# A decoder layer on eight cores: who issues the first weights, where the rows are normalised, and how many idle products run at the start

## The chip, the cores and the metric

The kernel runs on one Trainium2 chip, on 8 of its cores. Each core takes one of the 8 sequences of 128 rows and its own copy of all weights; the cores exchange nothing. The metric is the device time in microseconds (us) of the slowest core. Below, PE is TensorE, DVE VectorE, ACT ScalarE, POOL GpSimd and SP SyncE; a name with a q (SPq) is the engine's sequencer.

## The reference, cut to what matters

```python
def reference(x, ctx_4096, ...):
    x = x + ssm_block(_layernorm(x), ...)        # W_in, conv, silu, W_x, W_dt, scan, gate, W_out
    x = x + _L0_xattn_ref(_layernorm(x), ctx, ctx, Wq, Wk, Wv, Wd)   # 32 heads, 8 groups of keys
    x = x + _L0_ffn_ref(_layernorm(x), A_w, B_w, Wq_w, keys)         # 64 experts of rank 8, top 16
    return x

def ssm_block(h):                    # h: 128 rows x 512
    x, gate = split(h @ W_in.T)      # 2 x 1024 columns
    x = silu(conv_b + sum_j conv_w[:, j] * shifted(x, j))            # 4 taps
    ts, B, C = split(x @ W_x.T)      # 32 + 16 + 16 columns
    ts, B, C = rms(ts), rms(B), rms(C)
    dt = softplus(ts @ W_dt.T + b_dt);  A = -exp(A_log)
    state = state * exp(dt_t * A) + (dt_t * x_t) * B_t               # over 128 steps
    y = (sum_n state * C_t + x * D) * silu(gate)
    return y @ W_out.T
```

## The kernel before, in words

One program, written engine by engine; every engine runs its own list in the order in which it stands, and semaphores tie the lists together. All transfers are issued by SP, in one list, and land in the order of that list but for small overlaps.

The start of the program, which the change touches, goes like this.

- SP (L244 on) issues the rows x in two halves of 128 KB (L247, rows of 1 KB), the table `cst` of 88 KB (L248: A_log, the convolution's taps and bias, D), the x half of W_in in four transfers of 512 KB (L250, `w_x_in` into `w_big`, rows of 4 KB, each with its own semaphore `win_in[k]`), W_x (L251), W_dt (L252), the gate half of W_in in four (L254), the context (L255) and the first half of the key weights, 1 MB (L256). Then it waits for `ssm_ok`, writes the normalised B and C rows to memory (L259, `bc_rows`, 16 KB), issues a quarter of the key weights (L260, 512 KB), waits until `bc_rows` has landed, and reads it back spread over all partitions in eight transfers (L264, `bbc` for B and `cbc` for C, 256 KB each).
- DVE takes the statistics of x (L691, L693), then prepares A: it waits for `cst` and clips A_log (L696); then it writes the normalised rows `xn` (L678), waits for the turned rows and copies half of them (L683), and negates A after ACT's exponential (L702). After that come the taps of the convolution (L712).
- ACT loads its table (L446), computes 1/sqrt of the variance (L437, L439), the exponential of A (L450), copies the first half of the turned rows (L444), loads the Silu table (L452), and then alternates the first tap (L457) with Silu (L462) over the eight blocks c of 128 columns.
- PE first multiplies `ident` by `mask` WARM_UPS = 7 times into an unused bank (L1019), whose result nobody reads, turns the rows (L987, `turn_rows(0)`), and multiplies them by the eight blocks of W_in (L1013, `in_x`), four products each. In the trace each f32 product appears as two MATMUL records. Then W_x (L1050), mixed with the gate half (L1041), the means of squares (L1071) and W_dt (L1057).
- When the first `bbc` part has landed, DVE forms the first input of the scan (L777, `dbu_first`) and begins 32 scans (L788), each followed by a product with C (L799). The attention and the experts follow.

Of the kernel before, what the change touches and what calls it, by code (L numbers as in the profile page):

```python
# [20 lines left out]
SEQ, DM = 128, 512  # L21
# [22 lines left out]
UNIT = 2  # L44
UNITS = NC // UNIT
GATE_COPIES = (0, 2, 4, NC)
WARM_UPS = 7
WQ_SLOTS, WD_SLOTS, WD_HI_SLOTS = 4, 4, 3
DBU_SLOTS, CH_SLOTS = 3, 8
KEEP_WARM = 6  # L50
WIN_PER, WIN_DMAS = 2, NC // 2


def bass_decoder(nc, x, cst, w_x_in, w_gate, w_x, w_dt, ctx_t, w_k, w_v, w_out, w_q, w_d, w_a, w_b, w_r, keys, out):
    ctx = ExitStack()
    with ctx:
        def sb(name, shape, scope=ctx, dtype=F32):
            return scope.enter_context(nc.sbuf_tensor(name, shape, dtype))

        def sem(name):  # L60
            return ctx.enter_context(nc.semaphore(name))

        def sems(name, n):
            return [sem(f"{name}{k}") for k in range(n)]

        bank = [ctx.enter_context(nc.psum_tensor(f"bank{k}", [P, DM], F32))[:, :] for k in range(8)]
# [11 lines left out]
        win = w_big[:, :].rearrange("p (a c k d) -> p a c k d", a=2, c=NC, k=KT)  # L78
# [27 lines left out]
        ident = sb("ident", [P, P])  # L106
        mask = sb("mask", [P, P])
# [36 lines left out]
        with ExitStack() as sc:  # L144
# [30 lines left out]
        win_in, gate_in = sems("win_in", WIN_DMAS), sems("gate_in", WIN_DMAS)  # L175
# [8 lines left out]
        x_mv, ln_mv, ln_stat, ln_log, ln_rstd, mean_ok, xn_ok = (sem(n) for n in (  # L184
            "x_mv", "ln_mv", "ln_stat", "ln_log", "ln_rstd", "mean_ok", "xn_ok"))
# [58 lines left out]
        @block.sync  # L244
        def _(eng):
            for h, cols in enumerate(halves):
                eng.dma_start(xres[:, cols], x[:, cols]).then_inc(x_in[h], 16)  # L247
            eng.dma_start(cst_sb[:, :, :], cst).then_inc(cst_in, 16)  # L248
            for k in range(WIN_DMAS):
                eng.dma_start(win[:, 0, WIN_PER * k:WIN_PER * (k + 1)], w_x_in[k]).then_inc(win_in[k], 16)  # L250
            eng.dma_start(wx_sb[:, :, :], w_x).then_inc(wx_in, 16)  # L251
            eng.dma_start(wdt_sb[:, :], w_dt).then_inc(wdt_in, 16)  # L252
            for k in range(WIN_DMAS):
                eng.dma_start(win[:, 1, WIN_PER * k:WIN_PER * (k + 1)], w_gate[k]).then_inc(gate_in[k], 16)  # L254
            eng.dma_start(ctx_sb[:, :, :], ctx_t).then_inc(ctx_in, 16)  # L255
            eng.dma_start(wk_sb[:, 0:G // 2], w_k[0]).then_inc(wk_in[0], 16)  # L256

            eng.wait_ge(ssm_ok, 1)
            eng.dma_start(bc_dram, ssm[RDT:SSM, :]).then_inc(bc_out, 16)  # L259
            eng.dma_start(wk_sb[:, G // 2:3 * G // 4], w_k[1, :, 0:G // 4]).then_inc(wk_in[1], 16)  # L260
            eng.wait_ge(bc_out, 16)
            for is_c, j in ((0, 0), (0, 1), (0, 2), (1, 0), (0, 3), (1, 1), (1, 2), (1, 3)):
                tile, arrived, first = (cbc, c_in, NS) if is_c else (bbc, b_in, 0)
                eng.dma_start(tile[:, PART * j:PART * (j + 1), :],  # L264
                              bc_dram[None, first + PART * j:first + PART * (j + 1), :].broadcast_to([P, PART, SEQ])
                              ).then_inc(arrived[j], 16)
            eng.dma_start(wk_sb[:, 3 * G // 4:G], w_k[1, :, G // 4:]).then_inc(wk_in[2], 16)
            eng.dma_start(wo_sb[:, :, :], w_out).then_inc(wo_in, 16)

            eng.wait_ge(g_full, NC)  # L270
            eng.dma_start(wd_sb[:, 0], w_d[0]).then_inc(wd_in[0], 16)
            eng.dma_start(wq_sb[:, 0], w_q[0]).then_inc(wq_in[0], 16)
            eng.dma_start(wv_sb[:, :, :], w_v).then_inc(wv_in, 16)
            for g in range(1, WQ_SLOTS):
                if g == WQ_SLOTS - 1:

                    eng.wait_ge(dt_ok, UNITS)
                eng.dma_start(wq_sb[:, g], w_q[g]).then_inc(wq_in[g], 16)
                eng.dma_start(wd_sb[:, g], w_d[g]).then_inc(wd_in[g], 16)

            eng.wait_ge(o_full, 1)
            eng.dma_start(wr_sb, w_r).then_inc(wr_in, 16)
            eng.dma_start(keys_sb, keys).then_inc(keys_in, 16)
            eng.wait_ge(v_full, 2)
            eng.dma_start(experts[:, 0], w_a).then_inc(wa_in, 16)
            eng.dma_start(experts[:, 1], w_b).then_inc(wb_in, 16)
            for g in range(WQ_SLOTS, G):

                eng.wait_ge(q_full, g - WQ_SLOTS + 1)
                eng.dma_start(wq_sb[:, g % WQ_SLOTS], w_q[g]).then_inc(wq_in[g % WQ_SLOTS], 16)  # L290
                eng.wait_ge(wd_used, g - WD_SLOTS + 1)
                eng.dma_start(wd_sb[:, g % WD_SLOTS], w_d[g]).then_inc(wd_in[g % WD_SLOTS], 16)
            for k in range(2):
                eng.wait_ge(res_ok, k + 1)
                cols = slice(DM // 2 * k, DM // 2 * (k + 1))
                eng.dma_start(out[:, cols], res[:, cols]).then_inc(stored[k], 16)
            for k in range(2):
                eng.wait_ge(stored[k], 16)
# [132 lines left out]
        def _(eng):  # L431
            act = nc.scalar.activation

            def rstd_of(l):

                eng.wait_ge(ln_stat, l + 1)
                act(lnv[:, :], mv[:, 1:2], ACT.Ln, bias=eps_ln[:, :]).then_inc(ln_log, 1)  # L437
                eng.wait_ge(ln_log, l + 1)
                act(rstd[:, :], lnv[:, :], ACT.Exp, scale=-0.5).then_inc(ln_rstd, 1)  # L439

            def xt_copy(l):

                eng.wait_ge(xt_full, 2 * l + 1)
                act(xt[:, 0:2, :].rearrange("p k t -> p (k t)"), bank[0][:, 0:2 * SEQ], ACT.Copy).then_inc(xt_act, 1)  # L444

            nc.scalar.preload_act_table_set("natural_log_exp_and_others")  # L446
            eng.wait_ge(const_ok, 5)
            rstd_of(0)
            eng.wait_ge(al_ok, 1)
            act(na[:, :, :], na[:, :, :], ACT.Exp).then_inc(ea_ok, 1)  # L450
            xt_copy(0)
            nc.scalar.preload_act_table_set("silu_and_others")  # L452

            def first_tap(c):
# [211 lines left out]
        def _(eng):  # L666
# [8 lines left out]
            def normed():  # L675

                for cols in halves:
                    nc.vector.tensor_scalar(xn[:, cols], xres[:, cols], mv[:, 0:1], rstd[:, :], ALU.subtract,  # L678
                                            ALU.mult).then_inc(xn_ok, 1)

            def xt_copy(l):
                eng.wait_ge(xt_full, 2 * l + 2)
                nc.vector.tensor_copy(xt[:, 2:4, :].rearrange("p k t -> p (k t)"),  # L683
                                      bank[1][:, 0:2 * SEQ]).then_inc(xt_dve, 1)
# [4 lines left out]
            for h, cols in enumerate(halves):  # L689
# [2 lines left out]
            eng.wait_ge(x_mv, 2)  # L692
            nc.vector.bn_aggr(mv[:, :], x_stats[:, :, :]).then_inc(ln_stat, 1)  # L693

            eng.wait_ge(cst_in, 16)
            nc.vector.tensor_scalar(na[:, :, :], cst_sb[:, :, 0:NS], A_LOG_MAX, None,  # L696
                                    ALU.min).then_inc(al_ok, 1)
            eng.wait_ge(ln_rstd, 1)
            normed()
            xt_copy(0)  # L700
            eng.wait_ge(ea_ok, 1)
            nc.vector.tensor_scalar(na[:, :, :], na[:, :, :], -1.0, None, ALU.mult).then_inc(na_ok, 1)  # L702

# [277 lines left out]
        def _(eng):  # L981
            mm = nc.tensor.matmul

            def turn(src, k, to, full):

                for t in range(2):
                    ins = nc.tensor.transpose(to[:, SEQ * t:SEQ * (t + 1)], src[:, P * (k + t):P * (k + t + 1)],  # L987
                                              ident[:, :])
                ins.then_inc(full, 1)

            def turn_rows(l):
                for h in range(2):
                    eng.wait_ge(xn_ok, 2 * l + h + 1)
                    turn(xn, KT // 2 * h, bank[h], xt_full)
# [22 lines left out]
            eng.wait_ge(const_ok, 5)  # L1017
            for _ in range(WARM_UPS):
                mm(bank[7][:, 0:SEQ], ident[:, :], mask[:, :], start=True, stop=True)  # L1019
            turn_rows(0)  # L1020

            def in_x(c):
                eng.wait_ge(win_in[c // WIN_PER], 16)
                if c == NC - 1:

                    eng.wait_ge(conv_ok, 1)
                over_k(x_bank[c][:, 0:SEQ], lambda k: win[:, 0, c, k, :],
                       lambda k: xt[:, k, :], first_of=0 if c == 0 else None).then_inc(xp_full, 1)
# [350 lines left out]
```

## Time and profile before

| what | value |
|---|---|
| median of 3 runs | 190.83 us |
| lowest, highest | 190.63, 190.83 us |
| the profiled execution: span of its slowest core, core 4 | 187.0 us |
| spans of all cores in it | 181.1 to 187.0 us |
| share of that span in which PE, DVE, ACT, POOL are busy | 87%, 61%, 60%, 63% |

The profile is one execution. A span runs from a core's first instruction to its last; the median of the runs lies 3.8 us above the span of the slowest core, and this distance is taken as fixed. Engines overlap, so the busy shares do not add up to the span.

### The profile page before, as it was taken

The numbers are of one execution on the slowest core, as the hardware profiler recorded it, in microseconds if no ns is written. First come the engines' busy times: TensorE is split into PE (matmuls) and PEld (weight loads), VectorE is DVE, ScalarE is ACT, GpSimd is POOL, SyncE is SP. The second block draws the span as 40 slices with busy tenths as digits, with TensorE's granted clock in tenths as the row PEclk, the third lists the DMA queues.
The fourth block names the chain that finished last, engine by engine and source line by source line (L and its number), as shares of the span: only waits on it lengthen the run. The fifth ranks groups of instructions, "written<-read, shape, count | busy, mean of one in ns | idle before, by whom it ended". The sixth has DMA issues, their size and how long they took to land.

```text
span 187.0 us, 3198 instructions; the slowest of 8 cores (181.1 to 187.0 us)
## 1 busy us (share of the span) xinstructions
PE 163.2 (87%) x1131; PEld 145.7 (78%) x1131; DVE 114.2 (61%) x240; ACT 111.8 (60%) x312; POOL 117.4 (63%) x89
## 2 busy tenths in 40 slices
PE   5399999356998877787789999999999999999994
PEld 5299899356987656566566998989999898978893
DVE  2328555799999999999947044343324324174563
ACT  2336698246676776668851574968477484954230
POOL 5001335594977767667299458598979969649120
PEclk9999999955899999999999999999999999999999
DMA  4899955999999999600001001978593960000001
GB/s 68 235 338 322 360 127 142 329 202 299 314 351 317 361 330 368 289 2 5 0 0 63 4 0 42 307 328 298 174 363 128 384 228 5 0 0 0 0 5 56
DMA packets 7054, 33.38 MB, mean 179 GB/s; under 512 B 925, under 2 KB 1597, under 8 KB 4350
## 3 DMA queue, kind: packets, MB, share of 16 engines
q1 hardware_dynamic: 7038, 33.18, 53.8%
q8 instruction: 9, 0.15, 0.3%
q14 instruction: 7, 0.06, 0.1%
HBM read 32.89 MB, written 0.28 MB: 177 GB/s over the span
## 4 chain that ended last, share of the span: by engine, by line
PE 51%; issue 20%; DVE 12%; DMA 9%; POOL 3%; ACT 1%; SPq 1%; DVEq 0%; POOLq 0%
PE bank L1013 19%; PE bank L1005 5%; PE bank L1007 5%; PE bank L1006 5%; DVE ch L799 4%; DMA bbc<-bc_rows 4%; PE bank L1171 4%; DMA w_big<-in_w_x_in 4%; DVE bank L788 3%; PE bank L1180 2%; PE bank L1129 2%; POOL dbu L361 1%; PE bank L1041 1%; POOL dbu L375 1%; DMA bc_rows<-ssm 1%
## 5 line engine op out<-in xcount | busy, mean ns | idle before, releaser
L524 ACT ACTIVATE bank<-bank,na 128x127 f32<-128x127 f32 x124 | 34.4, 342 | 19.2 <-DVE bank L771 19.1
L1129 PEld LDWEIGHTS bank<-ch,ident 128*128 128x128 f32 x256 | 30.6, 191 | 15.3 <-DVE ch L799 14.8
L1129 PE MATMUL bank<-ch,ident 128*128 128x128 f32 x256 | 34.3, 281 | 9.0 <-DVE ch L799 9.0
L389 POOL TENSOR_TENSOR w_big_lo<-w_big,wd_hi 128x2048 fp32r<-128x2048 f32 (+1 forms) x9 | 36.9, 4097 | 8.4 <-ACT wd_hi L590 8.4
L375 POOL TENSOR_TENSOR dbu<-dtu,bbc 128x1024 f32<-128x1024 f32 x14 | 33.1, 2372 | 9.6 <-DVE bank L788 7.1
L788 DVE TENSOR_TENSOR_SCAN bank<-bank,dbu 128x512 f32<-128x512 f32 x32 | 38.9, 1216 | 0.0
L1013 PEld LDWEIGHTS bank<-xt,wq_sb 128*128 128x128 f32 x256 | 29.8, 192 | 0.6
L1013 PE MATMUL bank<-xt,wq_sb 128*128 128x128 f32 x256 | 30.0, 275 | 0.0
L582 ACT ACTIVATE pr<-sm,nmx 128x128 f32<-128x128 f32 x32 | 12.5, 390 | 16.0 <-DVE nmx L868 16.0
L799 DVE TENSOR_TENSOR ch<-bank,cbc 128x512 f32<-128x512 f32 x32 | 21.7, 680 | 0.0
L1013 PE MATMUL bank<-ctx_sb,w_kv 128*128 128x128 f32 x64 | 11.2, 351 | 6.2 <-DVE conv L734 4.7
L1013 PEld LDWEIGHTS bank<-ctx_sb,w_kv 128*128 128x128 f32 x64 | 10.6, 260 | 6.8 <-DVE conv L734 4.9
L878 DVE TENSOR_TENSOR pt_lo<-bank,pt_hi 128x512 fp32r<-128x512 f32 (+1 forms) x9 | 5.7, 631 | 16.1 <-ACT pt_hi L602 16.1
L590 ACT ACTIVATE wd_hi<-w_big 128x2048 fp32r<-128x2048 f32 x8 | 15.2, 1902 | 0.0
L1005 PE MATMUL bank<-wd_hi,at_hi 128*128 128x512 f32 (+1 forms) x36 | 14.3, 397 | 0.0
L1007 PE MATMUL bank<-w_big_lo,at_hi 128*128 128x512 f32 (+1 forms) x36 | 13.3, 370 | 0.0
L1006 PE MATMUL bank<-wd_hi,at_lo 128*128 128x512 f32 (+1 forms) x36 | 13.2, 368 | 0.0
L413 POOL TENSOR_TENSOR pr<-pr,rcp 128x512 f32<-128x512 f32 (+1 forms) x9 | 8.5, 948 | 7.5 <-DVE rcp L873 7.5
L406 POOL TENSOR_TENSOR w_kv_r<-w_kv,w_kv_r 128x512 fp32r<-128x512 f32 x8 | 9.9, 1279 | 3.6 <-ACT w_kv_r L616 3.6
L329 POOL TENSOR_TENSOR ud<-u,cst_sb 128x256 f32<-128x256 f32 x4 | 2.5, 616 | 15.4 <-ACT u L462 15.4
L864 DVE TENSOR_TENSOR sm<-bank,mask 128x512 f32<-128x512 f32 (+1 forms) x9 | 5.7, 632 | 10.4 <-PE bank L1171 10.4
L395 POOL TENSOR_TENSOR w_kv_r<-w_kv,w_kv_r 128x512 fp32r<-128x512 f32 x8 | 10.2, 1285 | 0.0
(158 smaller groups left out, 303.2 us busy)
## 6 DMA issues: line engine op xcount, KB each, us to landing
w_big<-in_w_d SPq DMA_DIRECT2D x8, 1024.0 KB, 13.5
wq_sb<-in_w_q SPq DMA_DIRECT2D x8, 1024.0 KB, 17.0
w_big<-in_w_x_in SPq DMA_DIRECT2D x4, 512.0 KB, 8.2
w_big<-in_w_gate SPq DMA_DIRECT2D x4, 512.0 KB, 12.7
wo_sb<-in_w_out SPq DMA_DIRECT2D x1, 2048.0 KB, 18.5
w_kv<-in_w_v SPq DMA_DIRECT2D x1, 2048.0 KB, 28.2
w_kv<-in_w_k SPq DMA_DIRECT2D x1, 1024.0 KB, 16.7
w_kv<-in_w_k SPq DMA_DIRECT2D x2, 512.0 KB, 9.1
```

The lines of the kernel that those rows point to most:

```text
L375: nc.gpsimd.tensor_tensor(dbu[:, i % DBU_SLOTS, :].rearrange("p (n t) -> p n t", n=2 * PART), dtu[:, c, None, :].broadcast_to([P, 2 * PART ...
L389: nc.gpsimd.tensor_tensor(wd_lo[:, s, heads], wd_sb[:, s, heads], wd_hi[:, g % WD_HI_SLOTS, heads].bitcast(F32), ALU.subtract).then_inc(wd ...
L524: last = act(bank[q % 4][:, SEQ * n + 1:SEQ * (n + 1)], source, ACT.Exp, scale=na[:, c, PART * j + n:PART * j + n + 1])
L582: last = act(pr[:, g % 2, j, :], sm[:, g % 2, j, :], ACT.Exp, bias=nmx[:, g % 2, j:j + 1], accum_out=psum_row[:, g % 2, j:j + 1])
L590: act(wd_hi[:, g % WD_HI_SLOTS], wd_sb[:, g % WD_SLOTS], ACT.Copy).then_inc(wd_hi_ok, 1)
L788: nc.vector.tensor_tensor_scan(bank[q % 4], bank[q % 4], dbu[:, q // 2 % DBU_SLOTS, COLS * (q % 2):COLS * (q % 2 + 1)], 0.0, ALU.mult, ALU ...
L799: nc.vector.tensor_tensor(ch[:, q % CH_SLOTS, :], bank[q % 4], cbc[:, PART * j:PART * (j + 1), :].rearrange("p n t -> p (n t)"), ALU.mult) ...
L1005: mm(to, w_hi, m_hi, start=first, stop=False)
L1006: mm(to, w_lo, m_hi, start=False, stop=False)
L1007: return mm(to, w_hi, m_lo, start=False, stop=last)
L1013: ins = mm(to, w(k), m(k), start=k == 0, stop=k == KT - 1)
L1129: ins = mm(to, ident[:, :], ch[:, q % CH_SLOTS, SEQ * n:SEQ * (n + 1)], start=False, stop=q % PARTS == PARTS - 1 and n == PART - 1)
```

## The change

It does three things.

1. The four transfers of the x half of W_in leave SP's list and are issued by ACT, ahead of its first table load. SP now waits, after `cst`, until the first of these four has landed (`win_in[0]`), and issues W_x and all that follows only then.
2. On DVE the wait for `cst` and the clipping of A_log come after the normalised rows and after the copy of the turned rows. On ACT the exponential of A comes after the copy of the turned rows in the same way.
3. WARM_UPS grows from 7 to 8, and 5 more such products stand behind `turn_rows(0)`, ahead of the first block of W_in.

```diff
-WARM_UPS = 7
+WARM_UPS, MORE_WARM_UPS = 8, 5
...
             eng.dma_start(cst_sb[:, :, :], cst).then_inc(cst_in, 16)
-            for k in range(WIN_DMAS):
-                eng.dma_start(win[:, 0, WIN_PER * k:WIN_PER * (k + 1)], w_x_in[k]).then_inc(win_in[k], 16)
+
+            eng.wait_ge(win_in[0], 16)
             eng.dma_start(wx_sb[:, :, :], w_x).then_inc(wx_in, 16)
...
+            for k in range(WIN_DMAS):
+                eng.dma_start(win[:, 0, WIN_PER * k:WIN_PER * (k + 1)], w_x_in[k]).then_inc(win_in[k], 16)
             nc.scalar.preload_act_table_set("natural_log_exp_and_others")
             eng.wait_ge(const_ok, 5)
             rstd_of(0)
+            xt_copy(0)
             eng.wait_ge(al_ok, 1)
             act(na[:, :, :], na[:, :, :], ACT.Exp).then_inc(ea_ok, 1)
-            xt_copy(0)
             nc.scalar.preload_act_table_set("silu_and_others")
...
+            eng.wait_ge(ln_rstd, 1)
+            normed()
+            xt_copy(0)
             eng.wait_ge(cst_in, 16)
             nc.vector.tensor_scalar(na[:, :, :], cst_sb[:, :, 0:NS], A_LOG_MAX, None,
                                     ALU.min).then_inc(al_ok, 1)
-            eng.wait_ge(ln_rstd, 1)
-            normed()
-            xt_copy(0)
             eng.wait_ge(ea_ok, 1)
...
             turn_rows(0)
+            for _ in range(MORE_WARM_UPS):
+                mm(bank[7][:, 0:SEQ], ident[:, :], mask[:, :], start=True, stop=True)
```

SP's list at the start of the program, before the change (`w_big` takes both halves of W_in, `w_kv` the key weights):

```order
1 L247 DMA xres<-in_x 128x256 x2
2 L248 DMA cst_sb<-in_cst 128x176
3 L250 DMA w_big<-in_w_x_in 128x1024 x4
4 L251 DMA wx_sb<-in_w_x 128x512
5 L252 DMA wdt_sb<-in_w_dt 65x1024
```

And after it:

```order
1 L247 DMA xres<-in_x 128x256 x2
2 L248 DMA cst_sb<-in_cst 128x176
3 L251 DMA wx_sb<-in_w_x 128x512 [waits win_in0]
4 L252 DMA wdt_sb<-in_w_dt 65x1024
5 L254 DMA w_big<-in_w_gate 128x1024 x4
```

The four weight transfers are gone from SP, and W_x carries the new wait, with everything behind it. ACT's list at the same place, before (`xt` are the turned rows, `na` is A, `conv` the convolution):

```order
1 L446 ACT_TABLE_LOAD
2 L437 ACTIVATE lnv<-mv,eps_ln 128x1
3 L439 ACTIVATE rstd<-lnv 128x1
4 L450 ACTIVATE na<-na 128x128
5 L444 ACTIVATE xt<-bank 128x256
6 L452 ACT_TABLE_LOAD
```

And after:

```order
1 L447 DMA w_big<-in_w_x_in 128x1024 x4
2 L448 ACT_TABLE_LOAD
3 L437 ACTIVATE lnv<-mv,eps_ln 128x1
4 L439 ACTIVATE rstd<-lnv 128x1
5 L444 ACTIVATE xt<-bank 128x256
6 L453 ACTIVATE na<-na 128x128
7 L454 ACT_TABLE_LOAD
```

The transfers stand at the head of ACT's list, and the exponential of A now stands between the copy of the turned rows and the Silu table. On PE, after the change:

```order
1 L1021 MATMUL bank<-mask,ident 128x128 x8
2 L989 MATMUL bank<-ident,xn 128x128 x4
3 L1024 MATMUL bank<-mask,ident 128x128 x5
4 L1015 MATMUL bank<-xt,w_big 128x128 x32
5 L1054 MATMUL bank<-u,wx_sb 64x128 x5
```

Row 1 had 7 products before, and row 3 did not exist: the five products now stand between the turning of the rows and the first weights.

## Rows read from the trace of the kernel before

**Rows 1.** Span and mean granted TensorE clock of cores 2, 4 and 6

```profile
core 2: 185.0 us, clock 0.982
...
core 4: 187.0 us, clock 0.973
...
core 6: 181.1 us, clock 0.981
```

**Rows 2.** Chain that ended last, core 4: start us, duration us, what ran

```profile
2.19 7.04 DMA w_big<-in_w_x_in
9.27 9.55 PE bank L1013 x64
...
24.27 2.35 DMA bc_rows<-ssm
...
27.00 7.62 DMA bbc<-bc_rows
```

**Rows 3.** Timeline of DVE, cores 4, 2, 6: start, duration, [idle before, releaser]

```profile
34.04 0.69 DVE L777 TENSOR_TENSOR dbu<-dtu,bbc 128x512 f32<-128x512 f32 x1 [3.38 <-DMA bbc<-bc_rows]
...
32.09 0.69 DVE L777 TENSOR_TENSOR dbu<-dtu,bbc 128x512 f32<-128x512 f32 x1 [3.28 <-DMA bbc<-bc_rows]
...
28.39 0.69 DVE L777 TENSOR_TENSOR dbu<-dtu,bbc 128x512 f32<-128x512 f32 x1 [1.16 <-DMA bbc<-bc_rows]
```

**Rows 4.** The same chain view's row of `bc_rows`, cores 6 and 1

```profile
20.85 3.64 DMA bc_rows<-ssm
...
24.83 1.42 DMA bc_rows<-ssm
```

**Rows 5.** Timeline of SP, core 4 (two rows) and core 6

```profile
2.19 2.82 SPq L250 DMA_DIRECT2D w_big<-in_w_x_in  x4
...
9.72 0.44 SPq L256 DMA_DIRECT2D w_kv<-in_w_k  x1
...
8.86 0.54 SPq L256 DMA_DIRECT2D w_kv<-in_w_k  x1
```

**Rows 6.** DMA issues, core 4: KB each, us from issue to landing

```profile
w_kv<-in_w_k SPq DMA_DIRECT2D x1, 1024.0 KB, 16.7
w_kv<-in_w_k SPq DMA_DIRECT2D x1, 512.0 KB, 6.2
...
w_big<-in_w_x_in SPq DMA_DIRECT2D x4, 512.0 KB, 8.2
```

**Rows 7.** DMA issues, core 6

```profile
w_kv<-in_w_k SPq DMA_DIRECT2D x1, 1024.0 KB, 15.5
...
w_kv<-in_w_k SPq DMA_DIRECT2D x1, 512.0 KB, 4.4
```

**Rows 8.** Stretches of core 4: engines' busy us, PEclk, DMA share, GB/s

```profile
3.00:4.00 1.00, 1.00 (x6) 1.00 (x6) 0.46 (x2) 0.00 (x0) 0.62 (x4) 1.00 0.78 61
4.00:5.00 1.00, 1.00 (x7) 1.00 (x5) 0.61 (x2) 0.26 (x1) 0.00 (x0) 1.00 0.35 34
...
9.00:10.00 1.00, 0.73 (x3) 0.73 (x4) 0.32 (x2) 1.00 (x1) 0.00 (x0) 1.00 0.99 397
```

**Rows 9.** Timeline of PE, core 4 (two rows) and core 6

```profile
1.98 3.35 PE L1019 MATMUL bank<-mask,ident 128*128 128x128 f32 x14 [1.98 <-POOL mask L311]
7.61 1.12 PE L987 MATMUL bank<-ident,xn 128*128 128x128 f32 x4 [2.28 <-DVE xn L678]
...
7.99 7.41 PE L1013 MATMUL bank<-xt,w_big 128*128 128x128 f32 x64 [1.35 <-DMA w_big<-in_w_x_in]
```

**Rows 10.** Timelines of DVE and ACT, core 4

```profile
3.41 0.99 DVE L691 BATCH_NORM_STATS2 x_stats<-xres 128x6 f32<-128x256 f32 x2 [2.34 <-DMA xres<-in_x]
...
7.00 0.23 DVE L696 TENSOR_SCALAR na<-cst_sb 128x128 f32<-128x128 f32 x1 [2.36 <-DMA cst_sb<-in_cst]
...
5.07 0.20 ACT L439 ACTIVATE rstd<-lnv 128x1 f32<-128x1 f32 x1
...
8.74 1.28 ACT L452 ACT_TABLE_LOAD   x1
```

## The prediction

> **What bounds the kernel now.** I read the spans of the cores first, since the slowest one is the time. Core 4 sets it with 187.0 us, while core 6 needs 181.1 [rows 1]. The program is the same on both, so the next view to read is where they part. The chain that ended last gives for core 4 four pieces ahead of the scans: the first weights land at 9.2, PE multiplies by them until 18.8, `bc_rows` is issued at 24.3 and lands at 26.6, and then `bbc` is waited for until past 34 [rows 2]. DVE's timeline shows the end of that: the first input of the scan (L777) starts at 34.0 in core 4, 32.1 in core 2 and 28.4 in core 6, each time on the landing of `bbc` [rows 3]. From L777 to the end of the span it is 187.0 - 34.0 = 153.0 in core 4, 185.0 - 32.1 = 152.9 in core 2, 181.1 - 28.4 = 152.7 in core 6 [rows 1, 3]. So all that makes a core slow happens before L777, the change touches only that part, and its worth is how much earlier the latest `bbc` lands.
>
> What holds `bbc` back is the queue of transfers as well as the compute. In core 6 `bc_rows` was issued at 20.85 and took 3.64, landing at 24.5; in core 1 it took 1.42 [rows 4]. The 1 MB of key weights ahead of it in the queue landed at 8.9 + 15.5 = 24.4 in core 6 and at 9.7 + 16.7 = 26.4 in core 4 [rows 5 to 7], 0.1 to 0.2 before `bc_rows` landed there. So `bc_rows` lands at the later of (its issue + 1.4) and (the key weights' landing + 0.2), and in core 4 the queue decides, by 26.6 against 24.3 + 1.4 = 25.7. Earlier compute alone gives nothing at that point; the queue must drain earlier too.
>
> **First part: the weights on ACT's queue.** In core 4 the queue moved 61 and 34 GB/s in the two microseconds from 3 to 5, against 397 from 9 to 10 [rows 8]. The weights were issued at 2.19, behind x and `cst` [rows 5]. Issued by ACT at about 0.8, where its table load begins now, they come 1.4 earlier and no longer stand behind the two. The total to be moved does not change, so the queue drains earlier by the idle stretch that is filled: nothing, if the first access to the weights is slow wherever it lies; 1.8 if both microseconds run at 397 (2 x (1 - 48/397)). I take 1.2, a little under the 1.4 of the earlier issue, which is the nearest thing that a row shows. The key weights then land at 25.2 in core 4 and `bc_rows` at 25.4, provided that it is issued before 24.0.
>
> SP's new wait holds W_x, W_dt, the gate weights, the context, the key weights, and later `bc_rows`. The first weights landed 7.0 after their issue [rows 2]; from 0.8 on this is 7.8 at the latest, and less since they are not behind others. Core 4's key weights are issued at 9.7 and land 16.7 later [rows 5, 6], with the queue full of work until then, and the other three weight transfers still run when SP goes on. I cost the wait at 0; without that cover it costs its whole delay, about 2. The four issues took SP 2.8 [rows 5], so ACT's table load (1.28, rows 10) ends at 0.8 + 2.8 + 1.3 = 4.9, while the statistics are needed at 4.7 (5.07 less 0.3 for the step before it): 0.2 late, nothing if x is later.
>
> Against this stands x. Its rows are of 1 KB and share the 16 DMA engines with rows of 4 KB. If the two queues take turns row by row, the 256 KB of x pass with 1 MB of weights: at 397 GB/s 2.6. If x is served as before, 0. I take 1.0, as the two halves are issued first, and in the first microseconds the queue is not full [rows 8].
>
> The Trainium skill, page "DMA: Bandwidth & Descriptors", section "Issuing engines are not separate DMA queues", says that transfers issued by several engines run on the same DMA engines, interleave, and save only issue time. By that the gain of this part would be the 1.4 of issue alone and x would pay; the trace of before has one queue and can't show the interleaving. That case is the first rival below.
>
> **Second part: rows ahead of A.** In core 4 `rstd` was ready at 5.3, but DVE stood until 7.0 for `cst`, and the rows were turned from 7.61 [rows 9, 10]. Without that wait `xn` starts at 5.3 and the turning at 5.3 + (7.61 - 7.2) = 5.7; with x 1.0 later, at 6.7. That is 0.9 earlier than now. What is late next: clipping (0.23), exponential (about 0.3), Silu table (1.28) now follow the copy of the turned rows, which ends about 1.5 after the turning begins, at 8.2; so the table is there at 10.0. The first block of products is out at 9 + 0.9 = 9.9 or later, so the exposure is 0 to 0.4, and it lies behind the queue.
>
> **Third part: more idle products.** 14 records took 3.35, or 0.24 each, before, and 64 took 7.41, 0.116 each, in core 6 against 9.55 in core 4 [rows 2, 9]: the first pace is the 1.2 GHz level, the second 2.4 GHz. (The clock column reads 1.00 at 3 to 5 all the same [rows 8]; the pace is what counts.) The gap before the turning was 2.28, and PE entered core 4's first blocks at the low level. One product more in front is 0.5, wholly in a gap that ends at 6.7. Five behind the turning are 10 records, 1.2 at the high level and 2.4 at the low one; the turned rows are copied in 0.5 of it. So the first blocks start at 6.7 + 1.1 + 1.2..2.4 = 9.0 to 10.2, against 9.27 now. With PE at work almost from 2.0 on, I expect the high level there: 7.4 in place of 9.55. The blocks end at 16.4 to 17.6, against 18.8: 1.2 to 2.4 earlier, and `bc_rows` can be issued at 21.9 to 23.1, before the 24.0 that it may have.
>
> **After `bc_rows`.** Right behind it SP issues a quarter of the key weights, 512 KB, which took 6.2 in core 4, where the queue had nearly run dry, and 4.4 in core 6, where it stood behind a full one [rows 6, 7]. From the landing of `bc_rows` to L777 it was 34.0 - 26.6 = 7.4 in core 4, 28.4 - 24.5 = 3.9 in core 6 [rows 2 to 4]. If that transfer is issued 1.2 or more earlier relative to its place, core 4 moves toward the others. I take 6.2 for the 7.4: a gain of 1.2, between 0 and 3.5; core 2 shows by L777 at 32.1 that a core may well stay slow there.
>
> **The sum.** Core 4: 1.2 from the queue, 1.2 after it, span 187.0 - 2.4 = 184.6. Core 2, with 185.0 now, gets the 1.2 alone and would end at 183.8, so core 4 or one like it stays the slowest. 184.6 + 3.8 = 188.4 us.
>
> **The rivals.**
> - *x late and PE slow.* The rows take turns with the weights, x comes 2.6 later, the turning begins at 8.4, PE has stood for more than 2 us and is at the low level: five products 2.4, blocks from 11.9, lasting 9.55: they end at 21.5, 2.7 later than now. `bc_rows` is issued at 27.0 and lands at 28.4, 1.8 after the present 26.6: 192.6 us, slower. It decides from the point where the blocks end after 19.7 (issue past 25.2, landing past 26.6). For it: 1 KB rows against 4 KB rows, and the skill's rule above. Against: x is issued first, and the queue has room from 3 to 5 [rows 8].
> - *The queue is no faster.* The first access to the weights is slow wherever it lies and the low stretch only moves. `bc_rows` lands at 26.6 as now; what remains is 0 to 1.2 behind it: 189.6 to 190.8 us. For it: the low stretch from 3 to 5 lies behind the small `cst` and may be waiting, not missing work.
> - *All cores like core 6.* The queue gains the full 1.8 and the part after `bc_rows` takes 3.9 in the slowest: 24.8 + 3.9 = 28.7, plus 152.9 a span of 181.6, or 185.4 us; half way to it from the forecast 186.9. For it: core 6 did it. Against: core 2 had early compute too and still waited 3.28 for `bbc` [rows 3].
> - *The idle products do nothing.* The queue decides, so a level that does not rise costs only compute that has 0.9 to 2.1 of room. This alone stays within the forecast.
>
> **How the numbers follow.** The forecast, with the idle-product case in it, has 0.53 (its own range 187.3 to 189.8), x late 0.18, the unchanged queue 0.14, all like core 6 0.15. The range of 8 in 10 is 186.0 to 191.6: it leaves out most of x late and the tail below. A measurement of this kernel can tell about 0.2% (0.4 us) from no change. Faster: 0.53 + 0.15, and a little of the unchanged queue, 0.71; same 0.12; slower 0.17, the rest of x late.
>
> **What would show it.** In the changed profile: the key weights (1 MB) land about 1.2 earlier in each core; `bc_rows` lands right behind them; the rows of L777's kind start by 31.6 in the slowest core; the second half of x lands by 5; the 64 records of the first blocks take 7.4 to 8 in every core; from L777's kind to the end stays 153. If x lands past 6, or `bc_rows` is issued past 25, or the key weights land no earlier, the step named for it is wrong.

## The result, and the profile after

The changed kernel takes 192.55 us, the median of 10 runs (191.38 to 193.48); the kernel before, run beside it, takes 190.55 us (189.46 to 191.61). The ratio is 1.012, with a 95% interval of 1.009 to 1.015: slower by a little over 1%. The forecast was 188.4 us, and faster. Some executions of the kernels below were disturbed, most of them on a few cores at a lower clock and 4% or more longer; their ratios, medians and means over cores leave these out.

Spans of the changed kernel, three of its cores:

```profile
core 2: 189.6 us, clock 0.980
...
core 4: 185.3 us, clock 0.972
...
core 6: 189.6 us, clock 0.973
```

The slowest core is 2.6 us longer than in [rows 1], and core 6, the fastest before, is now one of the two slowest. The chain that ended last in core 6 of the changed kernel (start us, duration us, what) says where it begins:

```profile
1.25 7.37 DMA xres<-in_x
...
10.45 1.11 PE bank L989 x4
11.57 2.13 PE bank L1024 x10
13.70 7.33 PE bank L1015 x64
...
26.47 1.40 DMA bc_rows<-ssm
```

Before, the chain began with the weights and ended at this place in a wait for the queue [rows 2]. Now it begins with x. Its second half is issued at 1.25 and lands 7.4 later, the rows are turned at 10.45, the five idle products (L1024) take 2.1, and the blocks run at the high level, 7.3 for 64 records (0.115 each). `bc_rows` lands 1.40 after its issue: the key weights ahead of it landed at 26.1 in this core, before it was issued, so nothing in the queue holds it back any more.

The timeline of DVE in the same core shows the waits:

```profile
7.16 0.43 DVE L693 BATCH_NORM_STATS2 x_stats<-xres 128x6 f32<-128x256 f32 x1 [6.09 <-DMA xres<-in_x]
8.65 0.43 DVE L693 BATCH_NORM_STATS2 x_stats<-xres 128x6 f32<-128x256 f32 x1 [1.06 <-DMA xres<-in_x]
...
9.98 0.73 DVE L680 TENSOR_SCALAR xn<-xres,mv,rstd 128x256 f32<-128x256 f32 x2 [0.66 <-ACT rstd L439]
```

In [rows 10] the first of these stood at 3.41. Core 2's transfers, from issue to landing:

```profile
w_big<-in_w_x_in ACTq DMA_DIRECT2D x4, 512.0 KB, 9.0
...
w_kv<-in_w_k SPq DMA_DIRECT2D x1, 1024.0 KB, 14.7
...
xres<-in_x SPq DMA_DIRECT2D x2, 128.0 KB, 6.5
...
cst_sb<-in_cst SPq DMA_DIRECT2D x1, 88.0 KB, 9.5
```

From issue to landing the weights' median went from 8.2 [rows 6] to 9.0 behind an issue that is 1.4 earlier. x takes 6.5 in place of 2.6, and `cst` 9.5 in place of 5.3 (core 4 before).

One execution's slowest core says little about a change that acts on all eight. The next table has means over the eight cores of one profiled execution each, read from the timelines of DVE, PE and SP and from the landings in the trace (us). "rest" is the span less the start of L777.

| kernel | x in | W_in part 0 in | blocks start | blocks end | key weights in | bc_rows issued | bc_rows in | L777 | rest |
|---|---|---|---|---|---|---|---|---|---|
| before | 3.9 | 8.3 | 8.3 | 17.2 | 25.3 | 22.7 | 25.6 | 31.1 | 153.3 |
| changed | 7.8 | 6.2 | 12.6 | 20.5 | 25.7 | 25.9 | 27.4 | 33.6 | 154.2 |
| first part alone | 7.8 | 6.4 | 12.4 | 21.9 | 24.7 | 27.3 | 28.7 | 35.8 | 153.8 |
| second and third | 3.8 | 8.0 | 8.2 | 16.6 | 25.3 | 22.2 | 25.6 | 30.9 | 154.3 |
| changed, x on ACT's queue | 4.0 | 8.3 | 8.4 | 16.2 | 25.5 | 21.8 | 25.7 | 31.1 | 154.2 |
| changed, x in one piece | 6.0 | 6.6 | 10.9 | 18.8 | 24.9 | 24.2 | 25.8 | 31.9 | 154.3 |
| changed, no five products | 7.7 | 6.4 | 10.7 | 19.9 | 25.3 | 25.4 | 26.8 | 32.9 | 153.9 |
| changed, SP not waiting | 7.5 | 6.6 | 12.4 | 20.4 | 24.7 | 25.8 | 27.2 | 33.5 | 153.6 |

x comes 3.9 later and the first weights 2.1 earlier; the first blocks need both, and start 4.3 later. They run a little faster and end 3.3 later. `bc_rows` lands only 1.8 later, since before it waited for the key weights (2.8 from issue to landing, now 1.4). L777 starts 2.5 later, and the rest grows by 0.9.

Such means move from one execution to the next. The version with the second and third part was profiled twice: its key weights landed at 25.3 and 25.5 and L777 started at 30.9 and 31.1 (the second time in cores 2 to 7). Differences of a few tenths say little.

### The profile page after: what moved, and what is told of

It is laid out like the page before. It is cut to its first block, busy times and chain, and to the rows that moved or that the text cites. A ratio compares the mean times of both kernels' runs of the same rounds, so it can differ in the third digit from the quotient of the medians.

```text
span 189.6 us, 3222 instructions; the slowest of 8 cores (185.3 to 189.6 us)
## 1 busy us (share of the span) xinstructions
PE 162.9 (86%) x1143; PEld 146.0 (77%) x1143; DVE 115.1 (61%) x240; ACT 111.6 (59%) x312; POOL 117.3 (62%) x89
## 4 chain that ended last, share of the span: by engine, by line
PE 58%; issue 12%; DMA 11%; DVE 10%; SPq 3%; POOL 2%; ACT 2%; DVEq 0%; POOLq 0%; ACTq 0%
PE bank L1015 20%; DMA w_kv<-in_w_k 7%; PE bank L1133 6%; PE bank L1007 5%; PE bank L1009 5%; PE bank L1008 5%; PE bank L1175 4%; DMA xres<-in_x 4%; DVE ch L801 3%; SPq L264 3%; DVE bank L790 2%; PE bank L1184 2%; PE bank L989 1%; PE bank L1145 1%; PE bank L1045 1%
## 5 line engine op out<-in xcount | busy, mean ns | idle before, releaser
L1133 PEld LDWEIGHTS bank<-ch,ident 128*128 128x128 f32 x256 | 31.2, 195 | 14.6 <-DVE ch L801 14.1
L801 DVE TENSOR_TENSOR ch<-bank,cbc 128x512 f32<-128x512 f32 x32 | 21.8, 683 | 0.0
L1015 PE MATMUL bank<-ctx_sb,w_kv 128*128 128x128 f32 x64 | 9.6, 317 | 8.0 <-DMA w_kv<-in_w_k 4.6
L880 DVE TENSOR_TENSOR pt_lo<-bank,pt_hi 128x512 fp32r<-128x512 f32 (+1 forms) x9 | 5.7, 630 | 16.2 <-ACT pt_hi L604 16.2
L1015 PEld LDWEIGHTS bank<-ctx_sb,w_kv 128*128 128x128 f32 x64 | 9.0, 226 | 8.4 <-DMA w_kv<-in_w_k 4.8
## 6 DMA issues: line engine op xcount, KB each, us to landing
w_big<-in_w_gate SPq DMA_DIRECT2D x4, 512.0 KB, 10.9
```

What stands on the lines that cost most here:

```text
L801: nc.vector.tensor_tensor(ch[:, q % CH_SLOTS, :], bank[q % 4], cbc[:, PART * j:PART * (j + 1), :].rearrange("p n t -> p (n t)"), ALU.mult) ...
L1015: ins = mm(to, w(k), m(k), start=k == 0, stop=k == KT - 1)
L1133: ins = mm(to, ident[:, :], ch[:, q % CH_SLOTS, SEQ * n:SEQ * (n + 1)], start=False, stop=q % PARTS == PARTS - 1 and n == PART - 1)
```

## The experiments

**The three parts apart.** The first run keeps the first part of the diff alone (the weights on ACT, SP's wait).

> The kernel before with the first part alone: the x half of W_in issued by ACT, and SP waiting for its first transfer. Theory A (two queues share the DMA engines row by row, so x comes late): the second half of x lands at 6.4 to 8.6 us as in the changed kernel, and the time is 1.5 to 2.5 us above before, 192.0 to 193.0 us. Theory B (the five idle products behind the turning of the rows are what costs): this part alone costs under 0.5 us, 190.2 to 191.0 us. Theory C (SP's wait starves the queue): the key weights land more than 1 us later than before, at 27 us or more.

Ratio 1.019 (1.014 to 1.023), median 193.5 us. x lands at 7.8 on the mean, as in the changed kernel, and the key weights land at 24.7, so the queue was not starved. By its median this part alone is slower than the whole change, though the intervals touch, and 3.8 us above before (189.6 us), where theory A had 1.5 to 2.5. DVE's timeline in core 3 of this run shows one reason:

```profile
8.46 0.43 DVE L693 BATCH_NORM_STATS2 x_stats<-xres 128x6 f32<-128x256 f32 x1 [1.07 <-DMA xres<-in_x]
8.93 0.21 DVE L695 BATCH_NORM_AGGREGATE mv<-x_stats 128x2 f32<-128x12 f32 x1
11.16 0.23 DVE L698 TENSOR_SCALAR na<-cst_sb 128x128 f32<-128x128 f32 x1 [2.02 <-DMA cst_sb<-in_cst]
11.30 0.73 DVE L680 TENSOR_SCALAR xn<-xres,mv,rstd 128x256 f32<-128x256 f32 x2
```

`cst`, with 704 bytes a row, suffers like x, and without the second part the rows wait 2.02 for it. Theory B and C fall: there are no five idle products here, and the key weights are not late.

Then the second part alone, the third part alone, and both.

> The kernel before with the second part alone: rows normalised ahead of A's preparation. DVE's wait for cst goes from the path of xn; in the core that was slowest before it cost 1.8 us, in others 0 to 1.0. Theory A: x lands as before, xn starts 1.3 us after it in every core, the time is the same or up to 0.8 us lower, 189.8 to 190.6 us, because the queue in front of bc_rows still decides in most cores. If compute ahead of bc_rows decides everywhere: 1 to 1.5 us lower.

Ratio 0.999 (0.995 to 1.003), median 189.6 us beside 189.6. No difference, which is within theory A.

> The kernel before with the third part alone: 8 idle products in front and 5 behind the turning of the rows. Theory A: the 64 records of the first blocks take 7.4 to 8 us in most cores in place of 7.4 to 10.2, while the start of the blocks moves by 0 to 2 us; together between 0.6 lower and 0.6 higher than before, 189.9 to 191.2 us. Theory B (they are the cost): 1.5 to 2 us above before, 192.0 us or more.

Ratio 0.997 (0.994 to 1.000), median 189.1 us beside 189.6: between no difference and 0.6% faster, not slower.

> The changed kernel with its first part undone: all weights on SP's queue, SP without the new wait, the other two parts kept. Theory A: x lands by 4 us again in most cores and the time is at or below before, 189.5 to 190.7 us, so 2 to 3 us below the changed kernel. Theory B: the time stays near the changed kernel, 192 us or more.

Ratio 0.994 (0.990 to 0.998). The five idle products and the later A are kept, the time goes from 1.2% above before to 0.6% below it, and x lands at 3.8. The first part is the whole loss.

**Why x is late: the queue, or the early start?** Both halves of x move to ACT's queue, ahead of the weights; all else is as in the changed kernel.

```diff
 @block.sync
-            for h, cols in enumerate(halves):
-                eng.dma_start(xres[:, cols], x[:, cols]).then_inc(x_in[h], 16)
             eng.dma_start(cst_sb[:, :, :], cst).then_inc(cst_in, 16)
...
 @block.scalar
+            for h, cols in enumerate(halves):
+                eng.dma_start(xres[:, cols], x[:, cols]).then_inc(x_in[h], 16)
             for k in range(WIN_DMAS):
```

> The changed kernel, with the two halves of x issued by ACT as well, ahead of the weights on the same queue; SP keeps cst and all behind it. Theory A (x is late because its rows take turns with the weights' rows of another queue): with both on one queue in order the second half of x lands by 4.5 us in place of 7.8 on the mean of the cores, the first blocks start at 8 to 9 us in place of 12.6, and the time falls by 2 to 3 us to 189.5 to 190.5 us. Rival (any early start of the weights slows x, whatever the queue, since the memory is shared by all cores): x still lands past 6 us and the time stays at 191.5 us or more.

Ratio 0.997 (0.993 to 1.002): the loss is gone. Three rows of core 6, from the timelines of DVE and PE:

```profile
3.60 0.75 DVE L693 BATCH_NORM_STATS2 x_stats<-xres 128x6 f32<-128x256 f32 x2 [2.53 <-DMA xres<-in_x]
...
6.00 0.88 PE L989 MATMUL bank<-ident,xn 128*128 128x128 f32 x4 [0.23 <-DVE xn L680]
...
8.19 7.72 PE L1015 MATMUL bank<-xt,w_big 128*128 128x128 f32 x64 [0.20 <-DMA w_big<-in_w_x_in]
```

x lands at 4.0 on the mean of the cores. Weights issued by ACT, with the same idle products and SP's same wait, cost nothing as long as x stands ahead of them in the same queue. The weights' first part lands at 8.3, as before the change, so they gain nothing either: in this case their earlier landing was paid for by x. The rival's reason, memory that the cores share, was not tried by itself, but what the two queues moved while x was on its way can be counted, as the next run shows.

**What the two queues share by.** x goes as one transfer with rows of 2 KB, in place of two with rows of 1 KB; the bytes and the queues stay.

```diff
-            for h, cols in enumerate(halves):
-                eng.dma_start(xres[:, cols], x[:, cols]).then_inc(x_in[h], 16)
+            eng.dma_start(xres[:, :], x).then_inc(x_in[0], 16)
```

> The changed kernel with x as one transfer whose rows are 2 KB, in place of two with rows of 1 KB; it stays on SP's queue, the weights on ACT's. Theory A in its narrow form (the queues take turns row by row, so what counts is the number of rows of x, not its bytes): x has half as many turns to wait and lands at about 5.5 us on the mean of the cores in place of 7.8; the first blocks start about 2 us earlier, at 10 to 11 us, and the time falls by 1 to 2 us, to 190.3 to 191.5 us if before stands at 190. Rival (the queues share by bytes, or everything is slow at that time): x lands at 7.3 us or later and the time stays 1.0 to 1.5% above before.

x lands at 6.0 on the mean, in place of 7.8. That is between the 5.5 of the narrow theory and the 7.3 of the rival, nearer to the former. Against the 3.9 of before, halving the rows takes the delay from 3.9 to 2.1, a little under half of it away; up to 0.4 of that may come from the single issue, since the second half of x was issued 0.43 behind the first (0.82 and 1.25). The blocks start 1.7 earlier and L777 1.7 earlier. The ratio is 1.010 (1.004 to 1.016), the median 191.0 us, and its interval overlaps that of the changed kernel, so in the time the gain isn't settled. Core 7, the slowest of this run:

```profile
6.47 0.75 DVE L692 BATCH_NORM_STATS2 x_stats<-xres 128x6 f32<-128x256 f32 x2 [5.41 <-DMA xres<-in_x]
```

The packets of the changed kernel show the sharing itself. Core 2 from 3 to 5 us, while x was on its way (q1 is SP's queue and q10 ACT's; packets, MB, share of the 16 engines):

```profile
DMA packets 245, 0.56 MB, mean 282 GB/s; under 512 B 16, under 2 KB 138, under 8 KB 245
q10 hardware_dynamic: 111, 0.44, 83.2%
q1 hardware_dynamic: 134, 0.12, 26.3%
```

But for 16 tiny ones, each packet is one row of 4 KB or of 1 KB. The numbers of packets are nearly equal, and the bytes are about 4 to 1. By the packet records of all eight cores, 235 to 319 rows of the weights had started by the time the 256 rows of x had landed. With x in 128 rows of 2 KB it was 146 to 177, for 128 of x. That is the row count of the narrow theory, and shares by bytes are ruled out.

In core 2 x's second half lands at 8.5 and the weights' first two parts, 256 rows and 1 MB together, at 6.9 and 9.3, which agrees. The Trainium skill, page "DMA: Bandwidth & Descriptors", section "Queues, rings and completion order", says that each DMA engine goes round the queues that have work, a packet at a time. The trace agrees in its counts: packets of one row each, in nearly equal numbers.

**The five idle products and SP's wait.** Each is taken out of the changed kernel alone (`MORE_WARM_UPS = 0`; the line `eng.wait_ge(win_in[0], 16)` of SP removed).

> The changed kernel without the five idle products behind the turning of the rows. On the mean of the cores they take from the end of the turning to the first block about 2.1 us, of which 0.5 lie beside the copy of the turned rows. Theory A (with x late, PE has stood for 4 us and is at the low level, and the five buy the high level at about their own price): the blocks start 1.6 us earlier but take 9 to 9.5 us in place of 7.9, and the time is within 0.6 us of the changed kernel, 192.0 to 193.2 us. Theory B (the five are what makes the changed kernel slow): 1.5 us lower, 191.0 us or less.

Ratio 1.013 (1.008 to 1.017), beside 1.012 with them. PE's timeline in core 2 of this run, and then in core 2 of the changed kernel:

```profile
10.05 1.12 PE L989 MATMUL bank<-ident,xn 128*128 128x128 f32 x4 [4.29 <-DVE xn L680]
11.31 9.85 PE L1015 MATMUL bank<-xt,w_big 128*128 128x128 f32 x64
```

```profile
10.34 1.11 PE L989 MATMUL bank<-ident,xn 128*128 128x128 f32 x4 [4.57 <-DVE xn L680]
11.25 2.34 PE L1024 MATMUL bank<-mask,ident 128*128 128x128 f32 x10
13.38 7.96 PE L1015 MATMUL bank<-xt,w_big 128*128 128x128 f32 x64
```

Without them the blocks of this core start 2.1 earlier and take 1.9 longer, part of them at the 1.2 GHz pace (0.154 a record on the mean, between 0.24 and 0.116). On the mean of the eight cores the blocks start 1.9 earlier and take 1.3 longer, so they end 0.6 earlier, and the time shows no difference. The five buy the high level at their own price or a little more. Theory B falls here too.

> The changed kernel without SP's new wait: W_x, W_dt, the gate weights and the key weights are issued at once behind cst, beside the weights on ACT's queue. Theory A (the wait costs nothing, the queue has work throughout): x unchanged at about 7.8 us or a little later, key weights at 25 to 26 us, the fourth part of W_in 1 to 4 us later since it now shares with the gate weights, the time 192.5 to 194 us. Theory C (the wait starves the queue): key weights 1 us or more earlier than 25.7, time under 191.5 us.

Ratio 1.017 (1.013 to 1.022). The key weights land at 24.7 in place of 25.7, but `bc_rows` is issued after that anyway, and nothing is gained. SP's wait is no cause of the loss. Whether it holds the queue back is open: without it the key weights land 1.0 earlier, but the first part alone, which has the wait, has 24.7 too.

**Is the queue in front of `bc_rows` worth attacking?** In the kernel before and in the second and third part alone, the key weights land after `bc_rows` is issued. Two runs move them, both built on the second and third part.

```diff
             eng.dma_start(ctx_sb[:, :, :], ctx_t).then_inc(ctx_in, 16)
-            eng.dma_start(wk_sb[:, 0:G // 2], w_k[0]).then_inc(wk_in[0], 16)
...
+            eng.dma_start(wk_sb[:, 0:G // 2], w_k[0]).then_inc(wk_in[0], 16)
             eng.dma_start(wk_sb[:, 3 * G // 4:G], w_k[1, :, G // 4:]).then_inc(wk_in[2], 16)
```

> Second and third part without the first, and the first half of the key weights (1 MB) issued behind the eight spread transfers of B and C and no longer ahead of bc_rows. Theory A (in the kernels without ACT's queue bc_rows waits for the key weights to land, 25.3 against its issue at 22.2): bc_rows lands at its issue plus 1.4, 23.5 to 24 us on the mean in place of 25.6, the scans start 1 to 2 us earlier, and the time is 1 to 2 us below the version with the key weights in front: 188.0 to 189.0 us. Rival: the 1 MB only moves behind, PE waits for the keys and the state sums start late, so the time stays at 189.5 us or more.

The first half came true: `bc_rows` landed at 23.1 on the mean in place of 25.6, and L777 started at 29.4 in place of 30.9. The rest grew from 154.3 to 159.7, and the ratio is 1.024 (1.018 to 1.029). The chain of core 2 shows the new wait:

```profile
28.19 14.18 DMA w_kv<-in_w_k
42.37 0.14 issue
42.50 9.94 PE bank L1013 x64
```

PE computes the keys (64 records on L1013, a line that several products share) ahead of the state sums in its fixed order, and the sums then hold up the scans. The rival of this run was right. In the second run the 1 MB takes the place of the quarter right behind `bc_rows`, and that quarter goes behind the spread transfers.

> Second and third part without the first; the first half of the key weights (1 MB) is issued right behind bc_rows, and the quarter that stood there (512 KB) goes behind the spread transfers. Theory (bc_rows waits for the key weights in front; when they come too late, PE stands for them, as the version with them at the very end showed by a rest of 159.7 us from L777 to the end): bc_rows lands at issue plus 1.4, at 23 to 24 us, L777 starts at 29.5 to 30.3 us against 30.9, the rest stays at 154 to 155, time 0.3 to 1 us below the version p23_again. Rival: the keys' second half comes later and the rest grows by 2 us or more, time at or above p23_again.

Ratio 1.002 (0.998 to 1.005), against 0.994 for its partner. In cores 2, 3, 6 and 7 of its profile `bc_rows` landed at 23.3 on the mean, but L777 started hardly earlier (30.7, beside 30.9 and 31.1 in the two profiles of the partner): the spread transfers now stood behind 1 MB in place of 512 KB. The rest was 155.3 beside 154.3, a growth of 1.0 and not the 2 of the rival. In the time the rival's side is right. That the volume ahead of `bbc` holds L777, and not only what is ahead of `bc_rows`, fits this but rests on four cores of one execution.

> The changed kernel without its first part once more, as the partner of the other two on the same chip: 0.2 to 1.0% below before, as the first time (0.990 to 0.998).

Ratio 0.994 (0.991 to 0.998), median 188.5 us beside 189.5. With the first time, the version with the second and third part alone beats both kernels.

**One queue, weights ahead of `cst`.** Built on that version:

```diff
+            eng.dma_start(win[:, 0, 0:WIN_PER], w_x_in[0]).then_inc(win_in[0], 16)
             eng.dma_start(cst_sb[:, :, :], cst).then_inc(cst_in, 16)
-            for k in range(WIN_DMAS):
+            for k in range(1, WIN_DMAS):
```

> Second and third part without the first, and on SP's one queue the first 512 KB of W_in ahead of cst: x, W_in part 0, cst, the rest. Theory (what stands in front on the one queue sets the landing; cst is wanted only by the clipping of A, which now comes after the turned rows): x lands as before at 3.8 us, W_in's first part at 7 to 7.6 us in place of 8.0 to 8.8, the first blocks start 0.4 to 1 us earlier, and the time is 0 to 0.5% below the version without the swap, a ratio of 0.989 to 0.996 to before. Rival (the first part waits for its own slow first access, not for cst): it lands at 8 us or later and the ratio stays at 0.994 or above.

Ratio 0.996 (0.992 to 0.999), no better than without it. The weights' first part landed at 7.8 on the mean, in place of 8.0 and not by 7.6. The blocks started at 8.7, in place of 8.2: in six of the eight cores the first part had landed 0.5 or more before they started, so there the turned rows and the five idle products were waited for and not the weights. And `cst` now came late enough to be waited for. DVE in core 0 of this run:

```profile
9.62 0.23 DVE L700 TENSOR_SCALAR na<-cst_sb 128x128 f32<-128x128 f32 x1 [2.68 <-DMA cst_sb<-in_cst]
```

## Why the prediction was wrong

All three signs of a wrong step that the prediction named came. x landed past 6 in all eight cores (6.4 to 8.6), `bc_rows` was issued past 25 in seven of them, and the key weights landed no earlier on the mean.

**Where the program differs between cores** held in the main: most of what a core loses, it loses ahead of L777. The rest was 153.3 on the mean before and 154.2 after. The 0.9 were not foreseen. In core 6 PE waited 4.5 in one piece for the last key weights, 2.3 before, which fits spread transfers that are issued later and push those weights back. But every other kernel of the table has 153.6 to 154.3, with a late x and with a timely one, so the cause of the 0.9 is not shown.

**The queue gain, 1.2 with bounds 0 and 1.8, was nothing.** The key weights landed at 25.7 on the mean, 25.3 before. The page's line of moved GB/s, first for the kernel before (core 4), then for the changed one (core 2), in slices of a fortieth of the span (4.7 us):

```profile
GB/s 68 235 338 322 360 127 142 329 202 299 314 351 317 361 330 368 289 2 5 0 0 63 4 0 42 307 328 298 174 363 128 384 228 5 0 0 0 0 5 56
```

```profile
GB/s 123 246 272 323 353 36 130 240 274 269 301 368 337 330 335 349 361 38 5 0 0 62 3 0 0 302 365 245 197 347 128 410 204 26 0 0 0 3 2 55
```

The first slice rose from 68 to 123, as forecast, but the first four add up to 963 and to 964. The two lines are of different cores: core 2 of the kernel before has 275 in its third slice, so the fall there from 338 to 272 is one between cores in the main. The means over all eight cores say the same without this fault. From 0 to 5 us the rate rose from 88 to 144 GB/s, from 9.5 to 14.2 it fell from 296 to 279, and from 0 to 19 it was 251 and 254. What was filled in at the start was given back by 19 us. Why the later stretch is slower was not tried. The view of stretches for core 2 shows that it is slow even while the DMA engines are busy:

```profile
5.00:6.00 1.00, 0.77 (x4) 0.47 (x3) 0.00 (x0) 0.00 (x0) 0.00 (x0) 1.00 0.91 91
...
9.50:14.20 4.70, 3.86 (x18) 3.83 (x19) 1.52 (x5) 2.28 (x5) 0.00 (x0) 1.00 0.96 271
```

So the rate of 397 GB/s [rows 8], by which the upper bounds of the queue's gain and of x's delay were both worked out, was not to be had in those microseconds. Some of the gain may also have gone to SP's wait, as said above.

**The gain after `bc_rows`, 1.2 with bounds 0 and 3.5, was nothing too.** It was the other term of the sum. From the landing of `bc_rows` to L777 the two slowest starts of L777 show 7.4 and 7.5 (cores 2 and 7), as core 4 had 7.4 before, and the mean over the cores went from 5.5 to 6.2. The condition was that the transfer behind `bc_rows` be issued 1.2 earlier; it was issued 3.2 later on the mean.

**x, taken as 1.0 later with bounds 0 and 2.6, was 3.9 later. This is the step that failed,** and by it the sign: the rows were turned at 9.7 on the mean and not by 6.7, and `bc_rows` was issued at 25.9 and not by 24.0, which the gain of the queue needed. The upper bound had the right count, 256 KB of x with 1 MB of weights, and the wrong speed. Of the reasons for taking 1.0 (x is issued first; the queue has room from 3 to 5) the first counts for little, since ACT issues at 0.81, in the same moment as SP. The second was the stretch in which x itself landed before the change (3.9 on the mean), with only the small `cst` behind it, and now the weights took it. x on ACT's queue (x at 4.0, loss gone), x in one piece (6.0) and the count of packets show the sharing at work.

**SP's wait at 0** was right for the time of this kernel: its removal brought nothing. **ACT's table load** ends at 3.50 + 1.28 = 4.8, forecast 4.9, with x far later, so at no cost.

**The second part,** forecast to start the turning 0.9 earlier, is worth nothing alone (0.999), since `bc_rows` waits behind the queue, as the prediction had it. In the changed kernel it seems to be worth more than forecast, because the first part delays `cst` as well, to 10.8 on the mean: the first part alone is at 1.019.

**The third part** went nearly as forecast: five products 2.34 in seven of the eight cores, the price at the low level, and blocks of 7.9 on the mean in place of 8.9 (17.2 - 8.3), though 8.1, 8.4 and 8.5 in three cores where 7.4 to 8 was forecast for every one. As a pair the two parts give 0.6%. The sum had no term for this, as it took earlier compute alone to give nothing, and the profiles don't show where it comes from: `bc_rows` lands at 25.6 with and without them.

**The rival "x late and PE slow"** gave 192.6 us, and 192.55 was measured, with a chance of 0.18. The agreement is partly luck: x was 1.3 later than it said, PE was slow in the five idle products but not in the blocks, and the blocks ended at 20.8 to 21.4 in five cores, where it had 21.5. Its turning point, blocks ending after 19.7, held: five of the eight cores ended past it by 1.0 or more, and there `bc_rows` landed at its issue plus 1.4, at 27.7 to 28.3, past the 26.6 of before.

**The 3.8 us from the span to the time** were not a fixed distance. In all the other executions of this kernel and of the changed one whose spans are on record, the time lies 1.7 to 1.8 above the slowest core's span. So the profiled execution of the kernel before, at 187.0, was about 2 us quicker than the median of its runs. That leaves the differences that the forecast and the rivals were formed from as they are, but the profiled execution of the changed kernel (191.38 us) was only 1.2 quicker than its median. So the slowest spans of the two profiles differ by 2.6, and the medians of the times by 2.0.

## What to carry to other kernels

A second queue did not get more moved by 19 us at this start, where the engines were short of capacity; it changed who waits. A small, urgent transfer with short rows should stand ahead of the bulk in the same queue, since here, on another queue, it passed with about as many rows of bulk as it had itself, which cost 3.9 us for 256 KB. Before a transfer is moved to another queue, count the rows of what it will run beside, price them at the rate measured in that stretch and not at the best one, and ask which of the two is waited for.

## What the runs showed of the hardware

- Two queues shared the DMA engines by rows and not by bytes. While 256 rows of x (1 KB each) passed, 235 to 319 rows of weights (4 KB each) did; while 128 rows of x (2 KB each), 146 to 177. The same 256 KB of x landed at 7.8 us in 256 rows of 1 KB and at 6.0 in 128 rows of 2 KB; on one queue ahead of the weights at 4.0.
- Starting 2 MB of weights 1.4 us earlier did not raise what was moved by 19 us: 251 and 254 GB/s on the mean of the eight cores from 0 to 19.
- `bc_rows` took 1.4 us from issue to landing in all eight cores of the changed kernel, also where the key weights ahead of it landed up to 1.0 after its issue. In the kernel before, where they landed 1.5 to 3.5 after its issue, it landed 0.2 behind them.
